# Attention with experts on one core: the expert tiles begin at step 36 instead of 30

## The chip, the core and the metric

The kernel runs on one core of a Trainium2 chip. The metric is the device time of one execution in microseconds (us), the median of several runs. The core has five engines that run their own instruction streams and meet at semaphores: PE (matrix products), DVE and ACT (elementwise work), POOL and SP, which here mostly issue DMAs. Each engine works through its stream in the order in which the program wrote it.

## What is computed

x has 2048 tokens of 128 features. The output is x + s * g. Here s is causal attention with 16 heads of width 8 and a relative position bias, and g is silu of a mixture of 16 experts of which each token uses two:

```
xn = layernorm(x)
s  = attention(xn)                         # softmax(q k^T + bias) v, then Wo
logits = xn @ router_w.T + router_b
top_w, top_e = top_k(softmax(logits), 2); top_w /= sum(top_w)
for each expert e:
    y  = (silu(xn @ W1.T) * (xn @ W3.T)) @ W2.T
    yn = layernorm(y) * gm + bt
    out += coeff_e[:, None] * yn           # coeff_e: top_w where top_e == e, else 0
g  = silu(out)
x  = x + s * g
```

## The kernel before

**Steps.** Attention is cut into 4 groups of 4 heads, 4 chunks of 512 queries and, for each chunk, key tiles of 128. A step is one key tile of one chunk for one group: 40 steps a group (NS = 40; chunk 0 has steps 0 to 3, chunk 1 steps 4 to 11, chunk 2 steps 12 to 23, chunk 3 steps 24 to 39), 160 in all. "Step 82" is step 2 of group 2. In a step PE makes the scores (line 484), DVE adds the bias where the key tile is near the diagonal (line 790), ACT takes the exp in two pieces (line 653), and PE multiplies the probabilities of the step before with v (PV, line 471).

**What is put between.** Every engine has a function (`pe_between`, `act_between`, `dve_between`, `sync_between`, `pool_between`) that is called once a step and places all other work by tables of step numbers. On PE it stands between a step's scores and the PV of the step before. Its order on PE is: window, shift, output transposes, down, up, turn. One PSUM bank, `misc_ps`, serves windows (bounds for the next group's softmax, line 433), the shift (line 442), transposes of outputs (line 457), turns (line 513) and the last projections. Its uses are numbered in program order by `misc_uses`, and PE may write the bank only when DVE or ACT has freed the use before (`misc_free`).

**Experts.** Routing (steps 4 to 15 of group 0) gives each token two slots, sorted by expert. POOL scatters the tokens' rows to their slots in DRAM with 32 indirect DMAs (line 1300). 48 slot tiles of 128 follow, four to a turn. SP loads four tiles (`sync_slots`, line 1107), the first load in step TILE_STEP - 4 behind a wait for all scatters; PE transposes them (`pe_turn`, line 513), ACT copies them out (line 715). Tile s has its up product in step TILE_STEP + 2 s (`pe_up`, line 523, ACT's tanh on line 709) and its down product three steps later (`pe_down`, line 533); DVE centres and scales (lines 806 to 819), POOL makes the factor (lines 1168, 1171), SP stores the tile (line 1148) and loads an expert's weights (line 1103). With TILE_STEP = 30 turns lie in steps 28, 36, ... 116, ups in 30 to 124, downs in 33 to 127.

**The end.** Behind the last down step in its program POOL waits until all tiles are stored. Then it gathers both slots of every token with 32 indirect DMAs (line 1310), eight for each chunk of 512 tokens, chunks in order. In the steps of MIX_AT DVE mixes a chunk (`dve_mix`, lines 828 and 832), behind a wait for that chunk's gathers; ACT's tanh follows one step later (line 721), DVE's gating two steps later. From step 152 on PE turns and projects the attention outputs of chunks 0 to 2 (TO_O_AT, PROJECT_AT), and after step 159 those of chunk 3.

Of the kernel before, what the change touches and what calls it, by code (L numbers as in the profile page):

```python
# [67 lines left out]
ORDER = list(range(C))  # L68
# [8 lines left out]
P_BUFS = 2  # L77
YB = 4

TILE_STEP = 30  # L80
TILE_EVERY = 2
UP_AT = {TILE_STEP + TILE_EVERY * s: s for s in range(LOOP_TILES)}
DOWN_AT = {u + TILE_EVERY + 1: s for u, s in UP_AT.items()}
TURN_AT = {TILE_STEP + TILE_EVERY * (TB * m - 1): m for m in range(LOOP_TILES // TB)}
WINDOW_AT = {u: w for w, u in enumerate((17, 19, 21, 23, 25, 26, 29, 31))}
# [11 lines left out]
START_STEP, SLOT_STEP, ROW_STEP, FETCH_STEP = 12, 13, 15, 17  # L97
UP_LAST = max(DOWN_AT)
LATE = (G - 1) * NS
MIX_AT = {LATE + u: c for u, c in zip((14, 21, 25, 29), ORDER)}  # L100
TO_O_AT = {LATE + u: c for u, c in zip((32, 34, 36), ORDER)}
PROJECT_AT = {LATE + u: c for u, c in zip((33, 35, 37), ORDER)}

# [41 lines left out]
def build(nc, x, w_t, bqk, rows, rel, router_t, experts, hot, mask, ident, tri, iota, partition, ones, head_of, out):  # L145
# [13 lines left out]
    with ctx:  # L159
# [534 lines left out]
        def act_between(at):  # L694
# [15 lines left out]
            if at in TURN_AT:  # L710
# [6 lines left out]
                nc.scalar.sem_inc(att["misc_free"], 1)  # L717
            if at - 1 in MIX_AT:
                c = MIX_AT[at - 1]
                nc.scalar.wait_ge(mixed_ready, ORDER.index(c) + 1)  # L720
# [83 lines left out]
        def dve_centre(s, steps):  # L804
            nc.vector.wait_ge(down_in_psum, s + 1)
            steps.did(nc.vector.bn_stats(y_st6[:, :], down_ps))  # L806
            steps.wait()
            nc.vector.bn_aggr(y_mv[:, s % 2, :], y_st6[:, :]).then_inc(y_stats_ready, 1)  # L808
            nc.vector.wait_ge(y_stats_ready, s + 1)
            nc.vector.scalar_tensor_tensor(out=y_centred[s % 2][:, :], in0=down_ps, scalar=y_mv[:, s % 2, 0:1],  # L810
                                           in1=expert_w[s % WB][:, 3 * FF:3 * FF + D], op0=ALU.subtract,
                                           op1=ALU.mult).then_inc(y_centred_ready, 1)
# [11 lines left out]
        def dve_mix(steps, c):  # L824
            tiles = range(QC * c, QC * (c + 1))
            nc.vector.wait_ge(chosen_in[c], 16 * TOP * QC)
            for t in tiles:
                steps.did(nc.vector.tensor_scalar(chosen[1][:, t, :], chosen[1][:, t, :], weight[:, 1, t:t + 1],
                                                  None, ALU.mult))
            steps.wait()  # L830
            for t in tiles:
                last = nc.vector.scalar_tensor_tensor(out=mixed[:, t, :], in0=chosen[0][:, t, :],
                                                      scalar=weight[:, 0, t:t + 1], in1=chosen[1][:, t, :],
                                                      op0=ALU.mult, op1=ALU.add)
            last.then_inc(mixed_ready, 1)

        def dve_gated(steps, c):
            tiles = slice(QC * c, QC * (c + 1))
            nc.vector.wait_ge(tanh_ready, ORDER.index(c) + 1)
            nc.vector.scalar_tensor_tensor(out=gated[:, tiles, :], in0=gated[:, tiles, :], scalar=1.0,  # L840
                                           in1=mixed[:, tiles, :], op0=ALU.add, op1=ALU.mult).then_inc(gated_ready, 1)
            nc.vector.wait_ge(gated_ready, ORDER.index(c) + 1)
            steps.did(nc.vector.scalar_tensor_tensor(
                out=mixed[:, tiles, :], in0=gated[:, tiles, :], scalar=0.5,
                in1=row_sb[:, 0:D].unsqueeze(1).to_broadcast([P, QC, D]), op0=ALU.mult, op1=ALU.mult))
            steps.wait()
            nc.vector.tensor_tensor(x_sb[:, tiles, :], x_sb[:, tiles, :], mixed[:, tiles, :],
                                    ALU.add).then_inc(addend_ready, 1)
# [148 lines left out]
        def dve_between(at, steps):  # L997
# [36 lines left out]
            if at in DOWN_AT:  # L1034
                dve_centre(DOWN_AT[at], steps)
            if at in MIX_AT:
                dve_mix(steps, MIX_AT[at])
            if at - 2 in MIX_AT:
                dve_gated(steps, MIX_AT[at - 2])
            if at in PROJECT_AT:  # L1040
# [59 lines left out]
        def sync_fetch(s):  # L1100

            row = nc.sync.value_load(wrow_i[0:1, s:s + 1], min_val=0, max_val=(E - 1) * P)
            nc.sync.dma_start(expert_w[s % WB], experts[bass.ds(row, P), :]).then_inc(expert_in[s % WB], 16)
# [12 lines left out]
        def sync_between(at):  # L1116
# [14 lines left out]
            if at == FETCH_STEP:  # L1131
# [5 lines left out]
                for s in range(WB):  # L1137
                    sync_fetch(s)
            if at == TILE_STEP - 4:
                nc.sync.wait_ge(slots_filled, 16 * TOP * T)  # L1140
# [407 lines left out]
```

## Time and profile before

| | before |
|---|---|
| median of 3 runs | 484.13 us (482.9 to 484.18) |
| profiled execution | 483.09 us |
| its span, first to last instruction | 481.2 us |
| mean granted clock of PE | 0.925 |
| busy: PE, ACT, DVE, POOL | 88%, 66%, 60%, 24% |
| POOL's scatters, first and last start | 83.4, 122.9 us |
| POOL's gathers, first and last start | 393.9, 433.4 us |

The page divides the span into 40 slices of 12 us. A timeline row gives the start in us, the duration in us, the engine, the line, the operation, what it writes and reads, how many instructions are merged in the row, and in brackets how long the engine idled before it and what released it. Durations of one execution are used for sums; the median stands for the kernel.

### The profile page before, as it was taken

How to read it: one execution, taken by the hardware profiler on the slowest of the kernel's cores; microseconds unless marked ns; L12 is line 12 of the kernel's file. 1: busy time of each engine (PE TensorE's matmuls, PEld its weight loads, DVE VectorE, ACT ScalarE, POOL GpSimd, SP SyncE). 2: the span in 40 equal slices, each digit the busy share in tenths (PEclk: the TensorE clock that was granted, in tenths of full speed). 3: DMA queues.
4: the chain of work that ended last, by engine and by line, in shares of the span. 5: the costliest groups of instructions: out<-in, count | busy, mean ns of one | idle time of the engine just before them, and what ended most of it. 6: DMA issues, size and time to landing. Idle time of an engine off the chain costs nothing.

```text
span 481.2 us, 8419 instructions
## 1 busy us (share of the span) xinstructions
PE 423.7 (88%) x2863; PEld 185.7 (39%) x2863; DVE 288.0 (60%) x955; ACT 315.6 (66%) x427; POOL 115.0 (24%) x191
## 2 busy tenths in 40 slices
PE   7479888998399999999999999999999988898971
PEld 3245332122144455554544545554554521122420
DVE  5735577554063767686674868776664875677222
ACT  2644666577177677777668676776777677887740
POOL 4310020777201111111111111111111127770000
PEclk9866797599599999999999999999999999999995
DMA  5440779741204487443335496444343101120101
GB/s 150 128 119 7 256 226 261 211 159 50 65 3 125 150 238 215 129 137 129 117 108 165 150 255 193 132 128 141 87 137 103 56 20 52 50 55 12 44 23 29
DMA packets 38469, 57.96 MB, mean 120 GB/s; under 512 B 5330, under 2 KB 28306, under 8 KB 38418
## 3 DMA queue, kind: packets, MB, share of 16 engines
q1 hardware_dynamic: 35088, 51.75, 35.9%
q0 software_dynamic: 2624, 5.40, 3.7%
q8 instruction: 25, 0.41, 0.4%
q10 hardware_dynamic: 708, 0.21, 0.2%
q14 instruction: 24, 0.20, 0.1%
HBM read 43.61 MB, written 13.66 MB: 119 GB/s over the span
## 4 chain that ended last, share of the span: by engine, by line
PE 58%; DVE 12%; ACT 12%; POOL 8%; issue 5%; DMA 3%; DVEq 0%; POOLq 0%; ACTq 0%
PE ps L471 19%; PE ps L484 18%; ACT work L653 9%; PE ps L523 9%; POOL slots_in L1300 6%; DVE ps L790 4%; PE ps L533 3%; PE ps L1351 1%; PE ps L548 1%; PE ps L457 1%; PE ps L513 1%; DVE o_sb L765 1%; PE ps L504 1%; PE ps L556 1%; DVE row_max L735 1%
## 5 line engine op out<-in xcount | busy, mean ns | idle before, releaser
L653 ACT ACTIVATE work<-ps 128x1024 f32<-128x1024 f32 (+3 forms) x320 | 272.0, 895 | 116.8 <-DVE ps L790 73.2
L484 PE MATMUL ps<-aug 73*128 73x512 bf16 (+3 forms) x640 | 161.4, 364 | 15.9 <-ACT work L653 14.4
L471 PE MATMUL ps<-work,v_aug 128*9 128x512 f32 (+3 forms) x1280 | 153.5, 553 | 0.4 <-ACT work L653 0.4
L484 PEld LDWEIGHTS ps<-aug 73*128 73x128 bf16 x640 | 44.8, 99 | 185.0 <-ACT work L653 146.4
L790 DVE TENSOR_TENSOR ps<-ps,bias_pm 128x256 f32<-128x256 f32 (+1 forms) x304 | 95.1, 377 | 33.0 <-PE ps L484 32.3
L1168 POOL TENSOR_SCALAR y_eps<-y_mv 128x1 f32<-128x1 f32 x48 | 10.6, 222 | 219.3 <-DVE y_mv L808 219.3
L523 PE MATMUL ps<-work 128*128 128x128 f32 x384 | 51.0, 276 | 0.0
L523 PEld LDWEIGHTS ps<-work 128*128 128x128 f32 x384 | 48.4, 192 | 4.2 <-issue 1.2
L1300 POOL DMA_INDIRECT slots_in<-xn,slot_i x32 | 31.1, 971 | 27.8 <-DVE slot_i L965 18.3
L796 DVE SCALAR_TENSOR_TENSOR work<-work,ps 128x256 f32<-128x256 f32 x48 | 20.1, 418 | 28.5 <-ACT work L709 28.5
L735 DVE TENSOR_REDUCE row_max<-ps 128x8 f32<-128x512 f32 x32 | 22.1, 690 | 23.0 <-PE ps L433 22.7
L471 PEld LDWEIGHTS ps<-work,v_aug 128*9 128x9 f32 x1280 | 19.1, 89 | 33.0 <-issue 18.0
L1171 POOL TENSOR_TENSOR y_rstd<-y_eps,neg_half 128x1 f32<-128x1 f32 x48 | 27.2, 568 | 8.8 <-POOL y_eps L1168 8.8
L765 DVE COPY o_sb<-ps 128x512 f32<-128x512 f32 x16 | 11.1, 691 | 23.8 <-PE ps L471 23.7
L806 DVE BATCH_NORM_STATS2 y_st<-ps 128x6 f32<-128x128 f32 x48 | 14.1, 295 | 15.8 <-PE ps L533 15.8
L819 DVE SCALAR_TENSOR_TENSOR work<-y_centred,y_rstd,work 128x128 f32<-128x128 f32 x48 | 16.6, 346 | 10.7 <-POOL y_rstd L1171 10.6
L709 ACT ACTIVATE work<-ps 128x256 f32<-128x256 f32 x48 | 18.7, 389 | 2.1 <-PE ps L523 2.0
L810 DVE SCALAR_TENSOR_TENSOR y_centred<-ps,y_mv,work 128x128 f32<-128x128 f32 x48 | 16.8, 351 | 1.7
L1310 POOL DMA_INDIRECT xnT<-slots_out,slot_i x16 | 15.5, 972 | 8.5 <-issue 4.6
L1310 POOL DMA_INDIRECT xn<-slots_out,slot_i x16 | 15.5, 971 | 4.9 <-issue 4.9
L513 PE MATMUL ps<-ident_sb,work 128*128 128x128 f32 x48 | 7.7, 286 | 8.9 <-DMA work<-slots_in 8.9
L533 PE MATMUL ps<-work,other_hidden 128*128 128x128 f32 x96 | 14.9, 277 | 0.0
(126 smaller groups left out, 316.2 us busy)
## 6 DMA issues: line engine op xcount, KB each, us to landing
work<-in_experts SPq DMA_DIRECT2D x48, 512.0 KB, 3.4
aug<-parts_dram SPq DMA_DIRECT2D x28, 288.0 KB
slots_in<-bias_pm SPq DMA_DIRECT2D x4, 768.0 KB, 10.0
work<-slots_in SPq DMA_DIRECT2D x12, 256.0 KB, 2.9
slots_out<-work SPq DMA_DIRECT2D x48, 64.0 KB, 1.6
parts_dram<-work SPq DMA_DIRECT2D x12, 192.0 KB, 5.5
bias_pm<-bias_dram SPq DMA_DIRECT2D x4, 512.0 KB, 7.2
aug<-parts_dram POOLq DMA_DIRECT2D x4, 288.0 KB, 4.0
```

What stands on the lines that cost most here:

```text
L471: last = nc.tensor.matmul(out_ps[h * COLS:h * COLS + VW, col:CH], v[:, j, h, :], prob[buf][:, h, 0:n], start=(u in FIRST_STEP), stop=(u in ...
L484: nc.tensor.matmul(pair_ps[pair][:, i, 0:n], aug[b][0:ROWS, 1, j // QC, h, j % QC * P:(j % QC + 1) * P], aug[b][0:ROWS, 0, c, h, CH - n:CH ...
L523: last = nc.tensor.matmul(up_ps[:, f * P:(f + 1) * P], expert_w[s % WB][:, f * P:(f + 1) * P], slot_xT[:, s % TB, :], start=True, stop=True)
L533: last = nc.tensor.matmul(down_ps, hidden[s % 2][:, f * P:(f + 1) * P], expert_w[s % WB][:, 2 * FF + f * D:2 * FF + (f + 1) * D], start=(f ...
L653: nc.scalar.activation(prob[buf][:, 2 * pair:2 * pair + 2, 0:n], pair_ps[pair][:, :, 0:n], ACT.Exp).then_inc(s["probs_ready"], 1)
L709: nc.scalar.activation(gate, up_ps[:, 0:FF], ACT.Tanh, scale=0.5).then_inc(gate_ready, 1)
L735: nc.vector.reduce_max(row_max[:, c, :, t:t + WT].rearrange("p h t -> p t h"), misc_ps.rearrange("p (t h k) -> p t h k", t=WT, h=GH), AX.X ...
L790: nc.vector.tensor_tensor(view, view, bias_pm[:, bass.ds(head + h, 1), first:first + n].rearrange("p h n -> p (h n)"), ALU.add).then_inc(s ...
L796: steps.did(nc.vector.scalar_tensor_tensor(out=gate, in0=gate, scalar=1.0, in1=up_ps[:, 0:FF], op0=ALU.add, op1=ALU.mult))
L1171: nc.gpsimd.tensor_tensor(y_rstd[:, s % 2:s % 2 + 1], y_eps[:, :], neg_half[:, 0:1], ALU.pow).then_inc(y_rstd_ready, 1)
L1300: pool.indirect_dma_start(out=slots_in[:, :], out_offset=bass.IndirectOffsetOnAxis(ap=slot_i[:, k, t:t + 1], axis=0), in_=xn[:, t, :], in_ ...
L1310: pool.indirect_dma_start(out=chosen[k][:, t, :], out_offset=None, in_=slots_out[:, :], in_offset=bass.IndirectOffsetOnAxis(ap=slot_i[:, k ...
```

## The change

Two tables move. Expert tiles begin six steps later, and with TILE_STEP everything that is reckoned from it: turns go from steps 28, 36, ... 116 to 34, 42, ... 122, ups from 30 to 124 to 36 to 130, downs from 33 to 127 to 39 to 133, the first load of slots from step 26 to 32, and the place in POOL's program where the gathers stand from behind step 127 to behind step 133. The mixes of chunks 0 to 3 go from steps 134, 141, 145 and 149 to steps 139, 142, 146 and 149, and with them the tanh one step and the gating two steps behind. No instruction is added or removed.

```diff
-TILE_STEP = 30
+TILE_STEP = 36
 TILE_EVERY = 2
 UP_AT = {TILE_STEP + TILE_EVERY * s: s for s in range(LOOP_TILES)}
 DOWN_AT = {u + TILE_EVERY + 1: s for u, s in UP_AT.items()}
...
 LATE = (G - 1) * NS
-MIX_AT = {LATE + u: c for u, c in zip((14, 21, 25, 29), ORDER)}
+MIX_AT = {LATE + u: c for u, c in zip((19, 22, 26, 29), ORDER)}
```

## Rows read from the trace of the kernel before

**Rows 1.** The page, 40 equal slices: PE's busy tenths and granted clock.
```profile
PE   7479888998399999999999999999999988898971
PEclk9866797599599999999999999999999999999995
```
**Rows 2.** Timeline around step 28: start, us, engine, line, operation, count, [idle before].
```profile
119.12 1.94 ACT L653 ACTIVATE work<-ps 128x1024 f32<-128x1024 f32 x2 [0.59 <-DVE ps L790]
...
125.20 4.38 SPq L1107 DMA_DIRECT2D work<-slots_in  x2
...
128.05 1.12 PE L513 MATMUL ps<-ident_sb,work 128*128 128x128 f32 x4 [8.86 <-DMA work<-slots_in]
```
**Rows 3.** Timeline of ACT in group 0: exps that open steps 18 and 26.
```profile
97.23 3.45 ACT L653 ACTIVATE work<-ps 128x768 f32<-128x768 f32 x4 [1.13 <-DVE ps L790]
...
113.22 1.94 ACT L653 ACTIVATE work<-ps 128x1024 f32<-128x1024 f32 x2 [0.56 <-DVE ps L790]
```
**Rows 4.** Timeline of ACT: exps that open steps 34, 40, 52, 120, 128, 132, 134.
```profile
144.29 0.78 ACT L653 ACTIVATE work<-ps 128x256 f32<-128x256 f32 x2 [0.51 <-DVE ps L790]
...
160.31 1.94 ACT L653 ACTIVATE work<-ps 128x1024 f32<-128x1024 f32 x2 [1.03 <-DVE ps L790]
...
189.84 1.94 ACT L653 ACTIVATE work<-ps 128x1024 f32<-128x1024 f32 x2 [0.73 <-PE ps L484]
...
370.91 1.94 ACT L653 ACTIVATE work<-ps 128x1024 f32<-128x1024 f32 x2 [1.03 <-DVE ps L790]
...
390.30 1.94 ACT L653 ACTIVATE work<-ps 128x1024 f32<-128x1024 f32 x2 [1.19 <-DVE ps L790]
...
397.55 3.77 ACT L653 ACTIVATE work<-ps 128x1024 f32<-128x1024 f32 x4 [0.23 <-PE ps L484]
402.03 3.99 ACT L653 ACTIVATE work<-ps 128x1024 f32<-128x1024 f32 x4 [0.71 <-DVE ps L790]
```
**Rows 5.** Timeline of POOL: the first and the last of 32 gathers.
```profile
393.85 1.11 POOL L1310 DMA_INDIRECT xnT<-slots_out,slot_i  x1 [3.96 <-DMA slots_out<-work]
...
433.37 1.01 POOL L1310 DMA_INDIRECT xn<-slots_out,slot_i  x1 [0.30 <-issue]
```
**Rows 6.** Timeline of DVE: mix of chunk 3, then the bias of step 150.
```profile
435.98 0.88 DVE L828 TENSOR_SCALAR xn<-xn,weight 128x128 f32<-128x128 f32 x4 [1.06 <-DMA xn<-slots_out,slot_i]
436.89 1.14 DVE L832 SCALAR_TENSOR_TENSOR xnT<-xnT,weight,xn 128x128 f32<-128x128 f32 x4
438.16 1.43 DVE L790 TENSOR_TENSOR ps<-ps,bias_pm 128x256 f32<-128x256 f32 x4
```
**Rows 7.** Timeline of PE, steps 84 and 85: an up, a turn, a down.
```profile
275.24 1.06 PE L523 MATMUL ps<-work 128*128 128x128 f32 x8
...
276.13 0.60 PE L513 MATMUL ps<-ident_sb,work 128*128 128x128 f32 x4
...
277.88 0.61 PE L533 MATMUL ps<-work 128*128 128x128 f32 x4
```
**Rows 8.** Timeline of step 82: output transposes, PV, the end of normalising.
```profile
270.67 0.60 PE L457 MATMUL ps<-ident_sb,o_sb 128*128 128x128 f32 x4
...
272.09 0.83 PE L471 MATMUL ps<-work,v_aug 128*9 128x384 f32 x8
...
272.95 0.48 DVE L777 TENSOR_TENSOR o_all<-ps,l_rcp 128x32 f32<-128x32 f32 x4
```
**Rows 9.** Timeline of step 106: the up product, the end of normalising.
```profile
333.98 1.06 PE L523 MATMUL ps<-work 128*128 128x128 f32 x8
...
334.55 0.48 DVE L777 TENSOR_TENSOR o_all<-ps,l_rcp 128x32 f32<-128x32 f32 x4
```
**Rows 10.** Busy us by engine in two stretches, with PE's granted clock.
```profile
core 0: us, PE busy (x) PEld busy (x) DVE busy (x) ACT busy (x) POOL busy (x), PEclk, DMA share, GB/s
...
128.05:132.30 4.25, 4.25 (x16) 1.39 (x17) 0.00 (x0) 0.89 (x2) 0.00 (x0) 0.50 0.22 62
...
439.00:446.30 7.30, 6.38 (x37) 1.70 (x30) 4.00 (x9) 5.49 (x8) 0.00 (x0) 0.77 0.01 2
```

## The prediction

> **What bounds the kernel now.** I read the page first, the slices of PE and of its clock. PE is at nine tenths almost throughout, and the clock has a dip to one half in the middle of group 0 [rows 1]. The timeline around that dip shows why. Step 28 of group 0 starts on ACT at 119.12 us; SP issues the first load of slots at 125.20, when the last scatter has landed; PE's first transposes of slots (the first "turn") start at 128.05, after 8.86 us of idling for that load [rows 2]. With PE stand ACT and DVE. It is the one large hole between start and end.
>
> Then I read the stages apart. A step is taken to start when ACT starts its first exp. Without expert tiles a step takes 2.0 to 2.2 us: steps 18 to 25 lie between 97.23 and 113.22, steps 18 to 27 between 97.23 and 119.12 [rows 2, 3]. With tiles, groups 1 and 2 need 210.6 us for 80 steps, from 160.31 to 370.91 [rows 4], 2.63 us each.
>
> Last I read the end, where the experts are done. POOL waits for all expert outputs, then issues 32 gathers in a train, the first at 393.85, the last at 433.37 [rows 5], about 1.27 us apart. DVE mixes a chunk of 512 tokens when its eight gathers have landed. For chunk 3 it sat idle for its data until 435.98; the mix ends at 438.03 and the bias of step 150 begins at 438.16 [rows 6]. So the end already hangs on the train: chunk 3 lands last, in step 149, and the ten steps behind go on from there.
>
> **Part 1, the start.** TILE_STEP 36 moves the first turn from step 28 to 34, and in SP's program the first load of slots from step 26 to 32. That load is issued no later: SP stands at its wait for the scatters until 125.20 either way, and SP has nothing else to issue in steps 26 to 31. It lands by 128.05 as now. Steps 28 to 33 now run without tiles and without the wait. At 1.99 us a step (15.99 us for eight) they take 11.9, at 2.19 (21.89 for ten) 13.1; they hold windows like steps 18 to 25, and no output transposes like step 26, so I take 12.2. Step 34 starts at 119.1 + 12.2 = 131.3, some 3 us after the slots are there. The stall is gone, and the clock's dip with it.
>
> **Part 2, the expert stream.** The same 48 tiles run, one in two steps, over steps 36 to 133 instead of 30 to 127. I add up to the start of step 134:
> - Steps 34 to 39 took 16.0 us with tiles, 144.29 to 160.31 [rows 4]. The first tile's ramp now lies in them: an up product and two down products fall away (1.06 and 0.61 us of PE each, [rows 7]), which gives back between 0 and 2.3 us, since ACT's exps take over as the bound. Half of it: 14.9.
> - Groups 1 and 2: 210.6 as before.
> - Steps 120 to 131 now all hold tiles, like steps 40 to 51: 160.31 to 189.84, 29.5 us [rows 4].
> - Steps 132 and 133 hold one last down product: 4.5, from 397.55 to 402.03 [rows 4].
>
> The sum is 131.3 + 14.9 + 210.6 + 29.5 + 4.5 = 390.8, against 402.03 for the same step before.
>
> **Part 3, what the phase costs.** Turns come every eight steps and a group has 40, so they fall on the same places of each group: so far steps 4, 12, 20, 28 and 36, now 2, 10, 18, 26 and 34. All transposes share one PSUM bank, misc_ps, and each use waits until DVE or ACT has read the one before.
>
> At step 2 the outputs of the last chunk of the group before are transposed, and DVE must normalise them before the bank is free. In step 82 PE's output transposes start at 270.67 and PE is at PV by 272.09, while DVE's four normalising products run from 272.95 to 273.43 [rows 8]. A turn ahead of PV would wait from 272.1 to about 273.6 and take 0.60 itself [rows 7]: PV comes 2.1 us later, and behind it on PE are queued the scores of step 3, for which DVE's bias and ACT's exp wait. The turn that leaves step 4 gives back 0.5. That makes 1.6 us, three times (steps 42, 82, 122): 4.8.
>
> At step 26 a window, the output transposes and now the turn share the bank. The up product runs from 333.98 to 335.04, the normalising ends at 335.03 [rows 9]: a wait of 0.2 and the turn's 0.6, less 0.5 from step 28, is 0.3, twice: 0.6.
>
> The places 10, 18 and 34 against 12, 20 and 36 I take at nothing: 0.6 us of PE goes and comes. If only one side of that counts, each is -0.6 or +0.6, six times. No row shows a turn behind a normalisation, so the ends are wide. With the waits covered, each turn at steps 2 and 26 costs 0.1, and with the old places giving back all, part 3 is 0.5 - 3.6 = -3.1; with the new places costing all, 5.4 + 3.6 = 9.0. I take 5.4, by [rows 8], the nearest. Step 134 starts at 390.8 + 5.4 = 396.2.
>
> **Part 4, the end.** Before, step 128 started at 390.30 and the train 3.55 us later, at 393.85 [rows 4, 5]; in between lie scaling, store and landing of the last tile. Now the train starts at 396.2 + 3.55 = 399.75, 5.9 us later than before, though attention is 5.8 us earlier at that step: the experts end six steps later. The train is as long as it was, and chunk 3 lands 42.13 us behind its start (393.85 to 435.98, [rows 5, 6]): at 441.9. The mixes move to steps 139, 142 and 146, that of chunk 3 stays in step 149. Before, DVE was there 34 us after the start of step 134, which now gives 430; the waits for chunks 0 to 2 take up a part of the difference, but 441.9 is last in any case. Queued behind that mix is DVE's bias of step 150, behind the bias ACT's exp, behind the exp PE's scores of step 151. From step 150 on nothing is changed. So the end moves by the train's +5.9.
>
> PE then idles some us ahead of step 151. After the 8.86 us of idling the granted clock was one half from 128.05 to 132.30 [rows 10]; 4.25 us at half lose at most 2.1. From 439.0 to 446.3 it was at half for a part already, 0.77 in the mean [rows 10]. So of 0 to 2.1 I take 0.6. The Trainium skill, "TensorE: Matmul & The Clock Gate", section "The HAM clock gate", says that an idle PE falls to half rate; the trace agrees in its dip at group 0, and by that rule alone the sum would hold the upper end.
>
> The sum is +5.9 + 0.6 = +6.5 us. The profiled execution took 483.09 us around its span of 481.2; the median of the three runs lies 1.04 above it. On the median that is 484.1 + 6.5 = 490.6.
>
> **Rivals.**
> - The stall pays (faster). The turns at their new places land in idle time of PE, and the old places give theirs back: part 3 is -3.1 instead of 5.4, the train starts 2.6 us before 393.85, and the time is 481.5. It decides from the point where part 3 sums to less than -0.5. For it: without tiles PE waits for ACT and DVE in the narrow steps. Against it: PE is at step 82's PV when DVE has not begun to normalise [rows 8]. The Trainium skill, "Perfetto Trace Analysis", section "Optimization Strategy", tells one to find the gaps of the most contended engine and to let what they wait for come sooner; by it, a kernel loses what the gap on PE loses. The trace bears that out for the start and not for the end, where POOL's train comes last.
> - The phases cancel (no change). Part 3 sums to about 0, the train starts 0.5 later: 484.6. The same rows speak against it.
> - Worse than forecast. Turns at 10, 18 and 34 cost 0.6 each, nothing comes back, and the clock loses 2.1: 5.9 + 3.6 + 2.1 = 11.6, 495.7. For it: windows stand on both sides of step 18, in the same bank.
> - The stall only moves to step 34. For that, steps 28 to 33 would have to take under 8.9 us, and by [rows 3] they take 11.9 at the least. I give it no chance.
>
> **How the numbers follow.** The forecast has 0.68, worse than it 0.15, cancelling phases 0.08, faster 0.09. The range leaves out the last two and takes in nearly all of the other two, with the bounds of part 3 as far as that goes: 485.5 to 495.5. About 0.3%, 1.5 us, is what a measurement of this kernel can tell from no change. Faster by more 0.09, within it 0.08, slower by more 0.83.
>
> **What would show it.** Right: PE no longer waits for the first slots, and step 34 starts near 131; turns at steps 42, 82 and 122 wait one to two us behind the normalising; the first gather comes at 398 to 402; DVE idles for gathers in the mixes, longest for chunks 0 and 3; the bias of step 150 begins near 444, right behind a mix. Wrong: a first gather before 394, or a bias of step 150 that waits for PE's scores and not for the mix. Then the time goes with attention, and the kernel is faster.

## The result, and the profile after

The changed kernel takes 486.94 us, the median of five runs (485.69 to 487.44), against 484.13 us. The ratio is 1.0057, 95% interval 1.0034 to 1.0081: slower by 0.57%, 2.8 us. Two repeats beside the kernel before gave 1.0079 both times (1.0035 to 1.0124, and 1.0047 to 1.0110), which is 3.8 us. The forecast was slower by 6.5 us. The direction came true, but the forecast size is 2.3 times the 2.8 us of the first measurement and 1.7 times the 3.8 us of the repeats. The profiled execution took 485.69 us with a span of 483.9, 2.7 us more than before.

The page's slices, PE's busy tenths and granted clock, answer [rows 1]: the dip around 120 us is nearly gone, and PE has a hole near 440 us instead, and a smaller one near 405 us.

```profile
PE   7478887898898999989998999989998996885971
PEclk9867699999899999999999999999999999796997
```

The start, in the timeline (start, us, engine, line, operation, count, idle before). Step 28 opens with the first row. The two exps of step 34 are the rows at 127.17 and 127.95:

```profile
114.76 2.85 ACT L653 ACTIVATE work<-ps 128x1024 f32<-128x1024 f32 x3 [0.59 <-DVE ps L790]
...
125.31 0.38 SPq L1107 DMA_DIRECT2D work<-slots_in  x1
...
127.17 0.39 ACT L653 ACTIVATE work<-ps 128x256 f32<-128x256 f32 x1
127.95 0.38 ACT L653 ACTIVATE work<-ps 128x256 f32<-128x256 f32 x1 [0.39 <-DVE ps L790]
128.17 0.66 PE L513 MATMUL ps<-ident_sb,work 128*128 128x128 f32 x4 [0.73 <-DMA work<-slots_in]
128.75 1.90 PE L471 MATMUL ps<-work,v_aug 128*9 128x512 f32 x8
```

PE idles 0.73 us for the slots where it idled 8.86 [rows 2]. Further on, ACT's exps open steps 40, 120 and 134:

```profile
144.71 1.94 ACT L653 ACTIVATE work<-ps 128x1024 f32<-128x1024 f32 x2 [1.03 <-DVE ps L790]
...
358.21 1.94 ACT L653 ACTIVATE work<-ps 128x1024 f32<-128x1024 f32 x2 [1.04 <-DVE ps L790]
...
394.11 1.94 ACT L653 ACTIVATE work<-ps 128x1024 f32<-128x1024 f32 x2 [1.16 <-DVE ps L790]
```

Against [rows 4] attention is 15.6 us ahead at step 40, 12.7 at step 120 and 7.9 at step 134. The train of gathers, and DVE's mixes of chunks 0, 1, 2 and 3, the last with the bias of step 150 behind it:

```profile
397.15 1.11 POOL L1310 DMA_INDIRECT xnT<-slots_out,slot_i  x1 [3.21 <-DMA slots_out<-work]
...
437.56 0.94 POOL L1310 DMA_INDIRECT xn<-slots_out,slot_i  x1 [0.30 <-issue]
```

```profile
408.59 0.99 DVE L828 TENSOR_SCALAR xn<-xn,weight 128x128 f32<-128x128 f32 x4 [4.44 <-DMA xn<-slots_out,slot_i]
...
419.00 1.03 DVE L828 TENSOR_SCALAR xn<-xn,weight 128x128 f32<-128x128 f32 x4 [2.78 <-DMA xn<-slots_out,slot_i]
...
429.71 0.94 DVE L828 TENSOR_SCALAR xn<-xn,weight 128x128 f32<-128x128 f32 x4 [1.33 <-DMA xn<-slots_out,slot_i]
...
440.04 0.87 DVE L828 TENSOR_SCALAR xn<-xn,weight 128x128 f32<-128x128 f32 x4 [4.83 <-DMA xn<-slots_out,slot_i]
440.94 1.14 DVE L832 SCALAR_TENSOR_TENSOR xnT<-xnT,weight,xn 128x128 f32<-128x128 f32 x4
442.00 1.42 DVE L790 TENSOR_TENSOR ps<-ps,bias_pm 128x256 f32<-128x256 f32 x4
```

Against [rows 5] the train starts 3.3 us later, and against [rows 6] chunk 3 is mixed 4.1 us and the bias of step 150 begins 3.8 us later. DVE waits for gathers in all four mixes, 13.4 us in all, where it waited twice for 1.1. So the 7.9 us that attention had left at step 134 are lost, and 3.8 us more; the added waits for the train are 11.3 us of these 11.7.

### The profile page after: what moved, and what is told of

It reads as the page before. It is cut to its first block, busy times and chain, and to the rows that moved or that the text cites. A ratio compares the mean times of both kernels' runs of the same rounds, so it can differ in the third digit from the quotient of the medians.

```text
span 483.9 us, 8419 instructions
## 1 busy us (share of the span) xinstructions
PE 418.1 (86%) x2863; PEld 183.0 (38%) x2863; DVE 286.2 (59%) x955; ACT 315.3 (65%) x427; POOL 115.9 (24%) x191
## 4 chain that ended last, share of the span: by engine, by line
PE 54%; DVE 13%; POOL 13%; ACT 9%; issue 7%; DMA 3%; DVEq 0%; POOLq 0%; ACTq 0%
PE ps L471 18%; PE ps L484 17%; PE ps L523 8%; ACT work L653 7%; POOL slots_in L1300 6%; DVE ps L790 4%; POOL xnT L1310 3%; PE ps L533 3%; POOL xn L1310 3%; PE ps L548 1%; PE ps L513 1%; PE ps L1351 1%; PE ps L457 1%; DVE row_max L735 1%; DVE o_sb L765 1%
## 5 line engine op out<-in xcount | busy, mean ns | idle before, releaser
L484 PE MATMUL ps<-aug 73*128 73x512 bf16 (+3 forms) x640 | 159.5, 361 | 26.0 <-ACT work L653 24.4
L523 PE MATMUL ps<-work 128*128 128x128 f32 x384 | 50.9, 276 | 0.0
L1300 POOL DMA_INDIRECT slots_in<-xn,slot_i x32 | 31.1, 972 | 27.8 <-DVE slot_i L965 18.3
L735 DVE TENSOR_REDUCE row_max<-ps 128x8 f32<-128x512 f32 x32 | 22.1, 690 | 13.6 <-PE ps L433 13.4
L806 DVE BATCH_NORM_STATS2 y_st<-ps 128x6 f32<-128x128 f32 x48 | 14.1, 294 | 15.4 <-PE ps L533 15.4
L533 PE MATMUL ps<-work 128*128 128x128 f32 x96 | 15.0, 278 | 0.0
```

The source lines that it names most:

```text
L484: nc.tensor.matmul(pair_ps[pair][:, i, 0:n], aug[b][0:ROWS, 1, j // QC, h, j % QC * P:(j % QC + 1) * P], aug[b][0:ROWS, 0, c, h, CH - n:CH ...
L523: last = nc.tensor.matmul(up_ps[:, f * P:(f + 1) * P], expert_w[s % WB][:, f * P:(f + 1) * P], slot_xT[:, s % TB, :], start=True, stop=True)
L533: last = nc.tensor.matmul(down_ps, hidden[s % 2][:, f * P:(f + 1) * P], expert_w[s % WB][:, 2 * FF + f * D:2 * FF + (f + 1) * D], start=(f ...
L735: nc.vector.reduce_max(row_max[:, c, :, t:t + WT].rearrange("p h t -> p t h"), misc_ps.rearrange("p (t h k) -> p t h k", t=WT, h=GH), AX.X ...
L1300: pool.indirect_dma_start(out=slots_in[:, :], out_offset=bass.IndirectOffsetOnAxis(ap=slot_i[:, k, t:t + 1], axis=0), in_=xn[:, t, :], in_ ...
```

## The experiments

All kernels do the whole computation. Where a ratio is given, it stands against the kernel before, run in the same job.

### One half of the change at a time

The theory is that the end hangs on the start of the gather train, and so on when the expert tiles end. The rival is that the places of the mixes decide, since DVE holds up its biases behind a waiting mix. Tiles at step 36 with the mixes left:

```diff
-TILE_STEP = 30
+TILE_STEP = 36
```

> Tiles begin at step 36, mixes stay at steps 134, 141, 145 and 149. Theory (the gather train decides the end): DVE waits about 12 us in step 134 for chunk 0, is back at 410.8, and reaches chunk 3's mix near 438, still ahead of its last gather at about 440; the time is that of the changed kernel, 487 within 1 us. Rival (the places of the mixes decide, through what DVE holds up behind them): the long wait in step 134 is not made up, and the time is over 489 us.

The median is 486.68, ratio 1.006 (1.0015 to 1.0106), the same as with both halves. DVE's mix of chunk 0 in step 134, and that of chunk 3:

```profile
408.37 1.02 DVE L828 TENSOR_SCALAR xn<-xn,weight 128x128 f32<-128x128 f32 x4 [12.30 <-DMA xn<-slots_out,slot_i]
...
439.37 0.86 DVE L828 TENSOR_SCALAR xn<-xn,weight 128x128 f32<-128x128 f32 x4
```

Chunk 3's mix begins about as late as with moved mixes, though no longer with a wait of its own: the wait of 12.3 us for chunk 0 stands in the place of the four. Now the mixes alone:

```diff
-MIX_AT = {LATE + u: c for u, c in zip((14, 21, 25, 29), ORDER)}
+MIX_AT = {LATE + u: c for u, c in zip((19, 22, 26, 29), ORDER)}
```

> Tiles begin at step 30, mixes go to steps 139, 142, 146 and 149. Theory (the gather train decides): the train starts at 393.9 as before, chunk 3 is mixed from about 436, and the time is that of the kernel before, 484 within 1 us. Rival (the places of the mixes decide): it moves by 1.5 us or more, up if the change's loss comes from them.

484.75 us, ratio 1.0026 (0.9987 to 1.0066): no difference that shows. The train started at 395.75 in this execution, 1.9 us later than in the profiled kernel before; its scatters had begun 1.8 us later too (85.13 against 83.36). Chunk 3 was mixed from 438.12, again 42.4 us behind the train's start. Both runs speak for the theory: the loss comes with the tiles, wherever the first three mixes stand. The times alone don't settle it, since the two intervals overlap.

### The turn behind the normalising

This takes away the collision of step 2 alone. The turns of steps 42, 82 and 122 go one step later, everything else of the changed kernel stays.

```diff
+TURN_AT = {u + (u % NS == 2): m for u, m in TURN_AT.items()}
```

> The changed kernel, but the turns of steps 42, 82 and 122 stand one step later (43, 83, 123), so no turn waits behind the normalisation. Theory: each of these places gives back about 1.3 us, the first gather starts near 393.2 instead of 397.15, chunk 3 lands 4 us earlier, and the time is about 483 us, 1 us under the kernel before. Rival (that wait only holds up attention, which has time to spare before the end): the time stays at 487 within 1 us.

In the changed kernel the wait shows as forecast; step 42, PE and the end of DVE's normalising:

```profile
150.09 1.06 PE L523 MATMUL ps<-work 128*128 128x128 f32 x8
151.94 0.48 DVE L777 TENSOR_TENSOR o_all<-ps,l_rcp 128x32 f32<-128x32 f32 x4
...
152.57 0.63 PE L513 MATMUL ps<-ident_sb,work 128*128 128x128 f32 x4 [1.42 <-DVE o_all L777]
...
153.13 0.83 PE L471 MATMUL ps<-work,v_aug 128*9 128x384 f32 x8
```

With the turn in step 43, PV follows the up product at once (lines are one higher in this kernel):

```profile
148.65 1.06 PE L524 MATMUL ps<-work 128*128 128x128 f32 x8
149.63 0.83 PE L472 MATMUL ps<-work,v_aug 128*9 128x384 f32 x8
...
151.27 0.60 PE L514 MATMUL ps<-ident_sb,work 128*128 128x128 f32 x4
```

Steps 42 and 43 take 3.67 us together instead of 5.14, 1.47 less, and so do steps 82 and 83, and 122 and 123: 4.4 us in all. The train starts at 391.79 instead of 397.15, and chunk 3 is mixed from 434.96. Not all of these 5.4 us are the edit's: step 40, ahead of which nothing differs in the programs, started 1.4 us earlier in this execution. But the median was 485.14, ratio 1.0026 (0.9990 to 1.0063), about 2 us under the changed kernel where 4 were expected. The trace had step 150 earlier by 5.1 us and the end by 3.4, so the rest seemed lost behind step 150. It was run again, beside the unaltered changed kernel:

> The changed kernel with the turns of steps 42, 82 and 122 one step later, a second time, beside the changed kernel in the same job. In the first trace the train started 5.3 us earlier and step 150 5.1 us, while the medians differed by under 2 us. Theory (the train decides and the rest was the clock of the last stretch): train start near 392 to 394, chunk 3 mixed from 435 to 436, median 3 to 4 us under the changed kernel's. Rival (the gain is lost again behind step 150 in most runs): median within 1.5 us of the changed kernel's.

> The changed kernel unaltered, a third time, beside the one with later turns. First gather at 396 to 399, 486 to 488 us.

Now it took 483.54 us, ratio 0.9992 (0.9963 to 1.0021), and the unaltered one 488.04, ratio 1.0079 (1.0047 to 1.0110): 4.5 us apart. First gathers, with later turns and without:

```profile
393.10 1.11 POOL L1311 DMA_INDIRECT xnT<-slots_out,slot_i  x1 [3.21 <-DMA slots_out<-work]
```

```profile
396.62 1.11 POOL L1310 DMA_INDIRECT xnT<-slots_out,slot_i  x1 [3.21 <-DMA slots_out<-work]
```

So the collision costs the changed kernel 4.4 us ahead of the train, and about 2 to 4.5 us of the time by the two runs; without it the change makes no difference that shows. What lost 2 us in the first of them was not found.

### The wait for chunk 3

If the saved stall is paid back in the wait for the train, then mixing chunk 3 later must free the changed kernel and leave the kernel before as it is. Only the last place is altered, 29 to 34:

```diff
-MIX_AT = {LATE + u: c for u, c in zip((19, 22, 26, 29), ORDER)}
+MIX_AT = {LATE + u: c for u, c in zip((19, 22, 26, 34), ORDER)}
```

> The changed kernel, but chunk 3 is mixed in step 154 instead of 149; its gathers land at 440 as before, when the steps are near 146 to 150. Theory: the wait of 4.8 us and most of step 149's 8.4 us go away, step 150 starts near 437 instead of 442.8, some of it returns in the narrow steps around 154; the time is 482 to 483 us. Rival (something behind step 150 is late by itself, or the clock takes it back): 486 us or more.

In the kernel before, (14, 21, 25, 29) becomes (14, 21, 25, 34):

> The kernel before, with chunk 3 mixed in step 154 instead of 149. There DVE idled 1.06 us for chunk 3 and its bias was ready 0.1 us behind the mix. Theory (before the change the train was just level with attention; only the changed kernel waits for it): 483 to 484.5 us, at most 1 us under the kernel before, against 5.5 us that the same edit gave the changed kernel. Rival (the edit helps by itself, by thinning out DVE's work in step 149): 3 us or more under the kernel before.

The changed kernel falls to 480.99 us, ratio 0.9961 (0.9916 to 1.0006), 1.0 to 1.2% under the change's own ratios. The kernel before stays, 483.0 us, ratio 0.9999 (0.9959 to 1.0038), and its bias of step 150 begins at 438.59, without a mix ahead of it, instead of 438.16. Chunk 3's mix with the bias ahead of it, in the changed kernel, without a wait:

```profile
444.18 0.89 DVE L790 TENSOR_TENSOR ps<-ps,bias_pm 128x128 f32<-128x128 f32 x4
444.98 0.86 DVE L828 TENSOR_SCALAR xn<-xn,weight 128x128 f32<-128x128 f32 x4
```

That settles the place of the loss: the same edit is worth about 5 us after the change and nothing that shows (within some 2 us) ahead of it. It also shows what the kernel before did: its train and its attention ended level. In the changed kernel with this edit DVE still waits 4.40, 2.81 and 0.44 us for chunks 0 to 2.

### The start, and the clock

The changed kernel once more, to see what its start does:

> The changed kernel unaltered, once more. Theory (the start was mis-sized because steps 13 to 16 of the profiled kernel before ran at half clock, which the wait for slots hid): where steps 13 to 16 run at the full clock, step 34 starts near 127 and PE waits up to 1 us for the slots; where they don't, step 34 starts near 131.4 without a wait. The first gather then starts at 396 to 399; the time is 486 to 488 us.

486.91 us, ratio 1.0079 (1.0035 to 1.0124). Step 17 started at 89.6 and step 34 at 127.0, with a wait for slots of 1.2 us; in the repeat beside the later turns the two were 91.5 and 128.9, without a wait. In the kernel before step 17 started at 94.17. Up to there the two programs are the same; the clock was not. Between 77.7 and 94.8 the kernel before ran at half clock, and the changed one did not dip there. The kernel before with chunk 3 mixed late had a shorter dip and reached step 28 at 116.72 instead of 119.12, and its first turn came at the same time all the same:

```profile
116.72 1.94 ACT L653 ACTIVATE work<-ps 128x1024 f32<-128x1024 f32 x2 [0.59 <-DVE ps L790]
...
127.83 1.12 PE L513 MATMUL ps<-ident_sb,work 128*128 128x128 f32 x4 [11.04 <-DMA work<-slots_in]
```

So in the kernel before the wait for slots hides what the clock does to attention ahead of it, as long as the scatters keep their place: in these two executions they began at 83.36 and 83.39. Where they began 1.8 us later, in the run with the mixes alone, the first turn came at 129.69. The other clock term is that of the idling ahead of step 151. To test it, PE was given products in that gap whose result nobody reads:

```diff
+            if at == LATE + 30:
+                for _ in range(24):
+                    nc.tensor.matmul(up_ps, q_hi[:, 0, 0:P], q_hi[:, 0, :], start=True, stop=True)
```

> The changed kernel, with 24 products into an unused PSUM bank ahead of the PV in step 150, which nobody reads: about 5.2 us of PE work in the 5.8 us that PE idles for chunk 3's mix. Theory (the idling lowers the clock and steps 151 and 152 pay for it): the clock stays at full there, steps 151 and 152 take 4.5 to 5.2 us together instead of 6.0, and the time falls by about 1 us, to 486. Rival (the level of the clock behind the wait doesn't matter, DVE and ACT set these steps): they take 6.0 and the time is the same; if the products delay the scores, it is longer.

In the changed kernel PE's rows behind the gap, and the stretch in which the granted clock was low (the value 0.50, third from the end):

```profile
443.65 1.89 PE L484 MATMUL ps<-aug 73*128 73x512 bf16 x4 [5.82 <-ACT work L653]
445.47 1.47 PE L471 MATMUL ps<-work,v_aug 128*9 128x384 f32 x8
```

```profile
439.40:449.70 10.30, 6.05 (x28) 1.94 (x28) 6.85 (x19) 5.40 (x8) 0.00 (x0) 0.50 0.00 0
```

With the gap filled (23 of the 24 products are in the trace):

```profile
438.93 5.13 PE L604 MATMUL ps<-q_hi 128*128 128x512 bf16 x23
443.99 1.05 PE L471 MATMUL ps<-work,v_aug 128*9 128x512 f32 x8
444.97 1.04 PE L484 MATMUL ps<-aug 73*128 73x512 bf16 x4
445.94 0.83 PE L471 MATMUL ps<-work,v_aug 128*9 128x384 f32 x8
```

```profile
439.00:446.00 7.00, 7.00 (x39) 2.59 (x42) 4.14 (x14) 2.42 (x4) 0.00 (x0) 1.00 0.04 12
```

The clock stays at full (1.00, which is 2.4 GHz; 0.50 is the level of 1.2 GHz), and steps 151 and 152 take 4.37 us together instead of 6.04. Step 150 grows by 0.55, since the PV now stands behind the products. The net is 1.1 us in the trace. In the time, 486.42 us, ratio 1.0058 (1.0018 to 1.0098), it can't be told from nothing.

### With next to no waits for the train

Last, the turns one step later as above and all mixes behind their gathers, on the changed kernel:

```diff
-MIX_AT = {LATE + u: c for u, c in zip((19, 22, 26, 29), ORDER)}
+MIX_AT = {LATE + u: c for u, c in zip((21, 27, 31, 36), ORDER)}
```

> The changed kernel with the turns of steps 42, 82 and 122 one step later and the mixes in steps 141, 147, 151 and 156, each behind the landing of its gathers. Theory (the saved stall was paid back in waits for the train alone): no mix waits for gathers, step 159 starts near 446 instead of 465, and the time is 468 to 473 us. Rival (the ten steps at the end or PE set a bound of their own near the time of before): over 478 us.

468.15 us, ratio 0.9716 (0.9671 to 0.9762): 2.8% faster than the kernel before, and faster than the changed one. The first mix waits 0.48 us, the others not at all; the train starts at 392.88 and the last mix at 439.42, 3.7 us behind the landing of its last gather at 435.75:

```profile
404.35 0.96 DVE L828 TENSOR_SCALAR xn<-xn,weight 128x128 f32<-128x128 f32 x4 [0.48 <-DMA xn<-slots_out,slot_i]
...
439.42 0.87 DVE L828 TENSOR_SCALAR xn<-xn,weight 128x128 f32<-128x128 f32 x4
```

```profile
389.80:446.10 56.30, 51.63 (x343) 14.29 (x341) 35.39 (x109) 46.94 (x58) 31.90 (x32) 1.00 0.19 53
```

From step 134 to step 159 it takes 56.3 us at full clock, where the changed kernel takes 70.8, from 394.11 to 464.93. The kernel with later turns, run above, differs from this one in the places of the mixes alone. It took 483.54 us, 15.4 more, and its steps 134 to 149 took 49.5 us against 35.6 here. So the removed stall is worth a great deal once nothing behind it waits. Beside the kernel before with chunk 3 mixed late, which waits 0.99 us for chunk 0 and no more, it is 14.9 us. The kernel before with all four mixes late was not run; the waits that it could shed come to 2.1 us, 1.04 for chunk 0 and 1.06 for chunk 3.

## Why the prediction was wrong

The mechanism held, step by step. The saved stall, the later end of the experts, the train as what comes last, and DVE's bias of step 150 right behind chunk 3's mix are all in the trace, and the late mixes show that the loss sits there. What failed is the size, 6.5 us against 2.8, and two of its terms were mis-sized most: the start of step 34 in part 1 and the clock term of part 4. Of the signs named beforehand, step 34 near 131, a first gather at 398 to 402 and a bias of step 150 near 444 did not come; they came at 127.2, 397.15 and 442.0. The terms, on the profiled execution:

| term | predicted | measured |
|---|---|---|
| start of step 34 | 131.3 | 127.2 |
| steps 34 to 39 | 14.9 us | 17.5 us |
| groups 1 and 2, with the new phase | 214.4 us | 213.5 us |
| steps 120 to 131 | 31.1 us | 31.0 us |
| steps 132 and 133 | 4.5 us | 4.9 us |
| start of step 134 | 396.2 | 394.1 |
| first gather | 399.75 | 397.15 |
| chunk 3's mix | 441.9 | 440.0 |
| bias of step 150, against before | +5.9 us | +3.8 us |
| from there to the end, against before | +0.6 us | -1.1 us |

**The start, part 1.** The step that failed is the first sum, 119.1 + 12.2. Its second number was right: steps 28 to 33 took 12.4 us. The first was not a property of the kernel but of one execution. PE ran at half clock from 77.7 to 94.8 in it, a dip that [rows 1] show in the eighth slice and that I did not take out, because the wait for slots had hidden it. Once the wait is gone, the arrival counts: it came at 127.2, PE met the slots at their landing, and a shorter dip behind that wait (129 to 132, the PV of 1.90 us above) took part of it back in steps 34 to 39. At step 40 the net is 1.5 us less than predicted. The other executions bear this out: steps 28 to 33 took 12.4 us in all nine with tiles at step 36, but step 28 came at 112.2 to 116.8 in them, not at 119.1, and so step 34 started at 124.7 to 129.2, never at 131.3. In the repeat beside the later turns, which had neither a wait nor a dip there, steps 34 to 39 took 15.3 us, near the 14.9. I had also argued that PE would come 3 us behind the slots; it came 0.7 us ahead.

**The train, parts 3 and 4.** The rest of what the bias of step 150 came early is in smaller terms: 0.9 us in groups 1 and 2, and a train that began 3.04 us behind the start of step 134 instead of 3.55; slower gathers (last section) took 0.8 back. The first gather of the profiled kernel before was itself an early one: it came at 393.85, 394.27 and 395.75 in the three executions with tiles at step 30, and at 395.9 to 398.4 in the six with tiles at step 36 and the turns unmoved. Their means are 2.5 us apart, where 5.9 were forecast. The reading that DVE was at chunk 3's mix 34 us after the start of step 134 had the wait of 1.06 us in it; without it it is 32.9. That changed nothing in the sum.

**Behind step 150, part 4.** The clock term was put at +0.6, as a cost of the new idle gap. Steps 151 and 152 did pay for the gap, 1.7 us gross by the filled gap, but the kernel before paid nearly as much in the same two steps: 5.95 us against 6.04. From the start of step 150 to that of step 159 the difference is 0.1 us. The -1.1 of the table comes behind step 159, before and after:

```profile
461.00:481.20 20.20, 6.55 (x35) 3.11 (x35) 4.03 (x15) 2.52 (x3) 0.00 (x0) 0.64 0.06 17
```

```profile
464.90:483.90 19.00, 5.31 (x35) 2.24 (x35) 4.03 (x15) 2.54 (x4) 0.00 (x0) 0.82 0.07 19
```

The granted clock (third from the end) was 0.64 there before and 0.82 after. I had compared a cost that I could see coming with a stretch of before that I had read in one part only. The last stretch took 19.0 to 19.2 us in the three traces of the changed kernel, but 20.0 with the tiles alone moved and with the gap filled, so it is not shown that the change makes it shorter. The Trainium skill, "TensorE: Matmul & The Clock Gate", section "The HAM clock gate", says that an idle PE falls to half rate; the trace agrees in the gap, with 0.50 unfilled and 1.00 filled. The upper end of the term, 2.1 us, was not reached.

**What held.** The phase was sized well: 5.4 us predicted in all, 4.4 measured (213.5 against 210.6 in groups 1 and 2, 31.0 against 29.5 behind them). At step 2 the turn waited 1.42 us and cost 1.5 net each time, against 1.6; at step 26 it cost 0.3 net, as predicted. The moved turns at 10, 18 and 34 gave back about 0.3 us a group, where I had taken nothing. The rival by which the stall pays failed on the rows named against it, and the runs show on what it hung: with the turns one step later the phase cancels and the change makes no difference that shows; with the mixes behind the train as well, the stall does pay. The rule of the Trainium skill, "Perfetto Trace Analysis", section "Optimization Strategy", to close the gaps of the busiest engine, is borne out only in that last kernel, where the last thing to land no longer stands ahead of PE's work.

**What stays open.** Why the half-clock stretch around 80 us falls differently in executions of the same instructions was not found: 77.7 to 94.8 in the kernel before, 85 to 92 in it with chunk 3 late, 86 to 89 in the repeat of the changed one, none in its first profile. The same holds for the last stretch: the same program with later turns took 20.0 us behind step 159 in one execution and 19.0 in the other. With scatter of some us between runs, the share of each term in the medians is only known to about 1 us.

## What to carry to other kernels

When a wait is removed, ask what arrives last at the end, not only what idled at the start: here a train of 32 gathers started later because its producers were moved later, and the mixes placed in front of its landing lost the saved time again. Before using a time ahead of a long wait as a base, look whether the clock or another accident of that execution lies in it; the wait hid it, and the change takes the cover off. A consumer that waits in an in-order queue should stand behind the landing of its data by a margin, and what stands behind it in the queue is what the wait costs.

## What was not expected of the hardware

Six gathers of the changed kernel's train that ran beside or just behind DVE's gating took 1.14 to 1.37 us instead of 0.94. Two of them, and the gating:

```profile
413.59 1.19 POOL L1310 DMA_INDIRECT xn<-slots_out,slot_i  x1 [0.30 <-issue]
415.08 1.15 POOL L1310 DMA_INDIRECT xnT<-slots_out,slot_i  x1 [0.30 <-issue]
```

```profile
413.27 0.69 DVE L840 SCALAR_TENSOR_TENSOR xn<-xn,xnT 128x512 f32<-128x512 f32 x1 [1.18 <-ACT xn L721]
414.00 0.69 DVE L843 SCALAR_TENSOR_TENSOR xnT<-xn,row_sb 128x512 f32<-128x512 f32 x1
```

Chunk 3 was mixed 42.9 us behind the first gather instead of 42.1. In the kernel before, two such gathers were as slow and others beside gating were not, so this is a coincidence in time and no shown cause.
